# The end of the edge blocks of a graph layer: own rows, last messages, node weights and first nodes placed anew

## The diff under test

Five things are moved or cut. The own rows are added one slice at a time during the last three pairs, which are written out instead of looped on VectorE. The aggregation of block 159 moves behind the second of four outputs of block 160's second layer; block 160's messages are formed and split in halves. The node weights' remainders go from VectorE to GpSimd, behind its last gather. The first node group is transposed, rounded and subtracted in two halves (by k), and its first layer may start on the first half. The last node group is 452 columns wide in the first layer instead of 512.

```diff
+NL = NODES - (NODES - 1) // EB * EB
 # GpSimd, after its last gather
+            w_lo(2, e_in[0], KF, *w1["n"])
+            w_lo(3, e_in[1], KH, *w2["n"])
 # TensorE
-            def M1(b, par, kind, first=False, sets=J):
+            def M1(b, par, kind, first=False, n=EB, halves=False):
-                pe.wait_ge(elo_done, b + 1)
+                if halves:
+                    pe.wait_ge(elo_half, 1)
+                else:
+                    pe.wait_ge(elo_done, b + 1)
...
+                        if halves and k == 1 and m == 0:
+                            pe.wait_ge(elo_done, b + 1)
...
             M1(b, 1, "e", n=JL * P)
-            AGG(b - 2, 1, before)
-            M2(b - 1, 0, "e")
-            AGGX(b - 2, 1, more)
+            M2(b - 1, 0, "e", after={1: lambda: AGG(b - 2, 1, before), 2: lambda: AGGX(b - 2, 1, more_1)})
             M2(b, 1, "e", sets=JL)
...
-                    M1(b, b % 2, "n")
+                    M1(b, b % 2, "n", n=EB if g + 1 < GROUPS else NL, halves=g == 0)
 # ScalarE
-            E_HI(BLOCKS, 0)
+            act.wait_ge(m1_done, 4 * BLOCKS - 4)
+            act.wait_ge(tr_half, 1)
+            nc.scalar.copy(eT_hi[0][:, 0, :], eT[:, 0, :]).then_inc(ehi_half, 1)
+            act.wait_ge(tr_done, BLOCKS + 1)
+            nc.scalar.copy(eT_hi[0][:, 1, :], eT[:, 1, :]).then_inc(ehi_done, 1)
 # VectorE
+            def OWN(g, sums):
+                dve.wait_ge(own_in, 16 * (P // Q) ** 2)
+                dve.wait_ge(added, sums)
+                c = slice(g * S, (g + 1) * S)
+                nc.vector.tensor_tensor(acc[:, c, :], acc[:, c, :], h_own[:, c, :], ALU.add).then_inc(own_added, 1)
 # in a pair
                 SEL(b - 1, 0)
+                if own > 0:
+                    dve.wait_ge(addedx, ...)
+                    OWN(own - 1, b - 2)
                 PRE(b - 1, i + 1, 0)
...
                 SEL(b, 1)
+                if 0 < own < GROUPS:
+                    dve.wait_ge(addedx, ...)
+                    OWN(own, b)
                 PRE(b, i + 1, 1)
 # the last pairs
-            with dve.Fori(0, LOOP - 1) as i:
+            with dve.Fori(0, LOOP - 3) as i:
                 two(i)
-            two(LOOP - 1, last=True)
+            two(LOOP - 3, own=1)
+            two(LOOP - 2, own=3)
+            two(LOOP - 1, own=5, last=True)
 # behind the last pair
+            PRE(b - 1, b // 2, 0, halves=(0,))
+            ADD(b - 2, 1, w_1, own=GROUPS)
+            ADDX(b - 2, 1, w_1)
             SEL(b, 1)
-            next_w = windows(b - 1)
-            for g in range(GROUPS):
-                c = slice(g * S, (g + 1) * S)
-                nc.vector.tensor_tensor(acc[:, c, :], acc[:, c, :], h_own[:, c, :], ALU.add).then_inc(own_added, 1)
-            PRE(b - 1, b // 2, 0)
-            MSG_REST(b - 1, 0, J)
+            w_0 = windows(b - 1)
+            MSG_REST(b - 1, 0, 0, 2)
+            w_1 = windows(b)
+            PRE(b - 1, b // 2, 0, halves=(1,))
...
-            MSG_REST(b, 1, JL)
-            ADD(b - 1, 0, next_w)
-            w_lo(2, e_in[0], KF, *w1["n"])
-            w = windows(b)
-            ADD(b, 1, w)
+            MSG_REST(b - 1, 0, 2, 2)
+            MSG_REST(b, 1, 0, JL)
+            ADD(b - 1, 0, w_0)
+            ADD(b, 1, w_1)
...
-            NODE_TR(0)
-            E_LO(BLOCKS, 0)
-            w_lo(3, e_in[1], KH, *w2["n"])
+            for k, done in ((0, tr_half), (1, tr_done)):
+                nc.vector.transpose(eT[:, k, :].rearrange("p (w r) -> p w r", r=Q),
+                                    acc[:, 0:S, k * Q:(k + 1) * Q]).then_inc(done, 1)
+            dve.wait_ge(ehi_half, 1)
+            nc.vector.tensor_tensor(eT_lo[0][:, 0, :], eT[:, 0, :], eT_hi[0][:, 0, :].bitcast(F32),
+                                    ALU.subtract).then_inc(elo_half, 1)
+            dve.wait_ge(ehi_done, BLOCKS + 1)
+            nc.vector.tensor_tensor(eT_lo[0][:, 1, :], eT[:, 1, :], eT_hi[0][:, 1, :].bitcast(F32),
+                                    ALU.subtract).then_inc(elo_done, 1)
```

More of the change, by code:

```diff
@@ L211, in gnn_program @@
         ehi_done = sem("ehi_done")
+        tr_half = sem("tr_half")
+        ehi_half = sem("ehi_half")
+        elo_half = sem("elo_half")
         elo_done = sem("elo_done")
@@ L418, in index_T @@
                     last.then_inc(done, 1)
-            def M1(b, par, kind, first=False, sets=J):
+            def M1(b, par, kind, first=False, n=EB, halves=False):
                 hi, lo = w1[kind]
-                n = sets * P
-                pe.wait_ge(elo_done, b + 1)
+                if halves:
+                    pe.wait_ge(elo_half, 1)
+                else:
+                    pe.wait_ge(elo_done, b + 1)
                 for m in range(KH):
@@ L437, in M1, with M2 @@
                     last.then_inc(m1_done, 1)
-            def M2(b, par, kind, first=False, sets=J, after_one=None):
+            def M2(b, par, kind, first=False, sets=J, after={}):
                 hi, lo = w2[kind]
@@ L452, in M2 @@
                     last.then_inc(m2_done, 1 if j + 1 < sets else 1 + J - sets)
-                    if j == 0 and after_one is not None:
-                        after_one()
+                    if j in after:
+                        after[j]()
             extra = pe.alloc_register("pe_further_windows")
@@ L529, in rest @@
                         AGGX(b - 1, 0, more_0)
-                M2(b, 1, "e", after_one=rest)
+                M2(b, 1, "e", after={0: rest})
             b = BLOCKS - 1
-            more, before = further(b - 2), so_far()
-            M1(b, 1, "e", sets=JL)
-            AGG(b - 2, 1, before)
-            M2(b - 1, 0, "e")
-            AGGX(b - 2, 1, more)
+            more_1, more_0, more_last, before = further(b - 2), further(b - 1), further(b), so_far()
+            M1(b, 1, "e", n=JL * P)
+            M2(b - 1, 0, "e", after={1: lambda: AGG(b - 2, 1, before), 2: lambda: AGGX(b - 2, 1, more_1)})
             M2(b, 1, "e", sets=JL)
[L539 to L542, removed]
+            AGG(b - 1, 0, so_far())
+            AGGX(b - 1, 0, more_0)
+            AGG(b, 1, so_far(), JL)
+            AGGX(b, 1, more_last, JL)
             pe.wait_ge(wlo_done, 3)
@@ L584, in E_HI, with HIDDEN @@
                 nc.scalar.copy(eT_hi[par][:, :, :], eT[:, :, :]).then_inc(ehi_done, 1)
-            def HIDDEN(b, par, kind, first=0, chunks=range(KH), sets=J):
+            def HIDDEN(b, par, kind, first=0, chunks=range(KH), n=EB):
                 if not first:
@@ L675, in _ @@
             act.dma_start(staged(e_in[1], KH), Wn2.rearrange("(k p) h -> p k h", p=P)).then_inc(WN2_IN, 16)
-            HIDDEN(b + 1, 1, "e", sets=JL)
+            HIDDEN(b + 1, 1, "e", n=JL * P)
             act.wait_ge(own_in, 16 * (P // Q) ** 2)
@@ L687, in _ @@
                     E_HI(BLOCKS + g + 1, (g + 1) % 2)
-                HIDDEN(BLOCKS + g, g % 2, "n")
+                HIDDEN(BLOCKS + g, g % 2, "n", n=EB if g + 1 < GROUPS else NL)
         @block.vector
@@ L712, in index_float @@
                                              table.rearrange("b c (s g) -> b c g s", s=Q))
[L714 to L718, removed]
             def TR(b, half, par):
@@ L742, in NODE_TR, with HID_LO @@
                                     ).then_inc(tr_done, 1)
-            def HID_LO(b, par, first=False, chunks=range(KH), sets=J):
+            def HID_LO(b, par, first=False, chunks=range(KH), n=EB):
                 for m in chunks:
@@ L748, in HID_LO, with PRE @@
                         dve.wait_ge(m2_done, 4 * b - 4)
-                    n = sets * P
                     nc.vector.tensor_tensor(hid_lo[par][:, m, 0:n], hid[m][:, 0:n],
                                             hid_hi[par][:, m, 0:n].bitcast(F32), ALU.subtract).then_inc(hlo_done, 1)
-            def PRE(b, half, par):
-                for q in range(2):
+            def PRE(b, half, par, halves=range(2)):
+                for q in halves:
                     dve.wait_ge(m2_done, 4 * b + 2 * q + 2)
@@ L759, in PRE, with MSG_REST @@
                                             ALU.add).then_inc(pre_done, 1)
-            def MSG_REST(b, par, sets):
-                dve.wait_ge(mhi_done, 2 * b + 2)
+            def MSG_REST(b, par, first_set=0, sets=J):
+                n = 2 if first_set + sets > J // 2 or b == BLOCKS - 1 else 1
+                by = 2 if sets == J or b == BLOCKS - 1 else 1
+                dve.wait_ge(mhi_done, 2 * b + n)
                 m, top = msg[par], msg_top[par]
+                s = slice(first_set, first_set + sets)
                 for c, done in ((0, mmid_done), (1, mlo_done)):
                     if c == 1:
-                        dve.wait_ge(mmid_done, 2 * b + 2)
-                    nc.vector.tensor_tensor(m[:, 0:sets, c + 1, :], m[:, 0:sets, c, :], top[:, 0:sets, c, :],
-                                            ALU.subtract).then_inc(done, 2)
+                        dve.wait_ge(mmid_done, 2 * b + n)
```

(81 more changed lines are left out.)

## The program it belongs to

```python
def reference(x, src, dst, edge, We1, be1, We2, be2, Wn1, bn1, Wn2, bn2, eps):
    mlp2 = lambda x, W1, b1, W2, b2: jax.nn.relu(x @ W1 + b1) @ W2 + b2
    h = jnp.maximum(_layernorm(x, axis=-1), 0.0)            # 2500 x 256
    e = mlp2(edge, We1, be1, We2, be2)                      # 82500 x 256, hidden 512
    msg = jax.nn.relu(h[src] + e)
    out_h = jax.ops.segment_sum(msg, dst, num_segments=2500)
    return x + mlp2((1.0 + eps[0]) * h + out_h, Wn1, bn1, Wn2, bn2)
```

## Baseline

| what | value |
|---|---|
| time, median of 3 | 2029.21 us (2028.44 to 2029.98) |
| profiled execution, its own time | 2028.67 us |
| its span in the profile | 2026.8 us |
| TensorE busy | 97% of the span |
| VectorE busy | 80% of the span |
| share of TensorE in the chain that ended last | 95% |
| granted TensorE clock, 1900 to 1925 us / 1950 to 1966 us / 1980 to 1991 us | 1.00 / 0.55 / 1.00 |
| TensorE's busy time, 1950 to 1966 us | 5.26 of 16.00 us |
| first-layer matmul of a node group in the chain, at full clock | 0.23 to 0.24 us each |
| splitting pass over 128 x 1024 messages (L768) | 1.21 us |
| GpSimd's subtraction for an edge weight (L379), two of them | 2.36 and 2.38 us |

### One profiled run, no edit

One profiled execution on the slowest core, in us unless ns is written; L12 is line 12 of the kernel. 1 busy time (PEld: TensorE's weight loads), 2 busy tenths in 40 slices (PEclk: granted clock), 3 DMA queues, 4 the chain that ended last, 5 costly groups with the idle time before them and its releaser, 6 DMA issues.

```text
span 2026.8 us, 46174 instructions
## 1 busy us (share of the span) xinstructions
PE 1975.7 (97%) x14584; PEld 1752.0 (86%) x14585; DVE 1620.2 (80%) x2412; ACT 1170.4 (58%) x1847; POOL 836.3 (41%) x828
## 2 busy tenths in 40 slices
PE   5899999999999999999999999999999999999979
PEld 4788888888888888888888888888888888888868
DVE  9788788788788878878888887887887888788775
ACT  4565565556556556656655655655665565565544
POOL 4444444444444444434444444443444444444310
PEclk8899999999999999999999999999999999999979
DMA  7456555445444444544544444444454444444322
GB/s 180 104 105 110 96 100 96 83 83 97 89 83 95 90 84 87 96 85 87 95 87 83 92 94 83 92 92 85 85 95 89 83 97 90 83 89 95 67 63 81
DMA packets 396737, 186.03 MB, mean 92 GB/s; under 512 B 363684, under 2 KB 375024, under 8 KB 396722
## 3 DMA queue, kind: packets, MB, share of 16 engines
q1 hardware_dynamic: 362962, 99.03, 27.1%
q0 software_dynamic: 31104, 84.98, 18.7%
q10 hardware_dynamic: 2656, 1.84, 0.4%
HBM read 177.95 MB, written 5.19 MB: 90 GB/s over the span
## 4 chain that ended last, share of the span: by engine, by line
PE 95%; DVE 2%; SPq 1%; ACT 1%; issue 1%; DMA 0%; DVEq 0%; ACTq 0%
PE psM L448 16%; PE psM L449 15%; PE psM L450 15%; PE psH L433 11%; PE psH L435 11%; PE psH L434 11%; PE psT L433 4%; PE psT L435 4%; PE psT L434 4%; PE psA L463 2%; PE psT L463 1%; DVE xh L891 1%; DMA xh<-in_x_dram 0%; DVE acc L990 0%; SPq L278 0%
## 5 line engine op out<-in xcount | busy, mean ns | idle before, releaser
L371 POOL DMA_INDIRECT hg<-h_rows,idx_now x648 | 784.3, 1210 | 285.2 <-issue 157.6
L448 PE MATMUL psM<-w2e_hi,hid_hi 128*128 128x256 f32 x2580 | 733.9, 284 | 8.0 <-DVE pre L758 8.0
L449 PE MATMUL psM<-w2e_lo,hid_hi 128*128 128x256 f32 x2580 | 725.3, 281 | 0.0
L450 PE MATMUL psM<-w2e_hi,hid_lo 128*128 128x256 f32 x2580 | 725.2, 281 | 0.0
L604 ACT ACTIVATE msg<-pre 128x512 f32<-128x512 f32 x322 | 203.8, 633 | 680.5 <-DVE pre L758 680.5
L448 PEld LDWEIGHTS psM<-w2e_hi,hid_hi 128*128 128x128 f32 x2580 | 487.9, 189 | 25.5 <-issue 21.7
L449 PEld LDWEIGHTS psM<-w2e_lo,hid_hi 128*128 128x128 f32 x2580 | 487.9, 189 | 3.4
L450 PEld LDWEIGHTS psM<-w2e_hi,hid_lo 128*128 128x128 f32 x2580 | 488.0, 189 | 0.0
L758 DVE TENSOR_TENSOR pre<-psM,hg 128x512 f32<-128x512 f32 x322 | 221.9, 690 | 251.7 <-PE psM L450 251.2
L768 DVE TENSOR_TENSOR msg<-msg 128x1024 f32<-128x1024 f32 x324 | 392.1, 1210 | 30.5 <-ACT msg L604 2.3
L433 PE MATMUL psH<-eT_hi,w1e_hi 128*128 128x512 f32 x972 | 387.5, 399 | 13.4 <-DVE eT_lo L733 12.9
(11 more groups left out here) (120 smaller groups left out, 1984.5 us busy)
## 6 DMA issues: line engine op xcount, KB each, us to landing
e_in<-in_edge_attr_dram SPq DMA_DIRECT2D x644, 128.0 KB, 3.8
hg<-h_rows,idx_now POOLq DMA_INDIRECT x648, 4.2
h_rows<-h_sb SPq DMA_DIRECT2D x5, 512.0 KB, 3.0
h_sb<-xh SPq DMA_DIRECT2D x16, 160.0 KB, 5.2
out_dram<-pre SPq DMA_DIRECT2D x9, 256.0 KB, 2.1
xh<-in_x_dram SPq DMA_DIRECT2D x4, 512.0 KB, 7.0
hg<-in_x_dram SPq DMA_DIRECT2D x4, 512.0 KB, 4.3
hg<-in_L_gnn_We_dram ACTq DMA_DIRECT2D x4, 128.0 KB, 2.7
```

Of the source, the lines that this page charges most:

```text
L371: pool.indirect_dma_start(out=hg[par][:, j, :], out_offset=None, in_=htab, in_offset=bass.IndirectOffsetOnAxis(ap=idx_now[par][:, j:j + 1] ...
L448: nc.tensor.matmul(ps, hid_hi[par][:, k, c], hi[:, k, :], start=(k == 0), stop=False)
L449: nc.tensor.matmul(ps, hid_hi[par][:, k, c], lo[:, k, :], start=False, stop=False)
L450: last = nc.tensor.matmul(ps, hid_lo[par][:, k, c], hi[:, k, :], start=False, stop=(k == KH - 1))
```

## Forecast, written ahead of the run

TensorE was taken as the bound nearly everywhere, VectorE's chain between last edges and first nodes; node work about 9 us earlier plus 0.65 us from the narrower group made 9.7 us: 2019.5 us, between 2016.5 and 2022.5.

## Timing with the edit

The kernel needs nearly the same time, 0.23% less.

| what | before | after |
|---|---|---|
| time, median | 2029.21 us | 2024.4 us (17 runs, 2022.9 to 2026.6) |
| ratio to before, 95% interval | | 0.9977 [0.9970, 0.9984] |
| profiled execution, its own time / its span | 2028.67 / 2026.8 us | 2023.40 / 2021.3 us |
| TensorE busy, 1950 to 1966 us | 5.26 of 16.00 us | 7.31 of 16.00 us |
| granted TensorE clock, 1950 to 1966 us | 0.55 | 0.68 |

The change made the kernel faster, by about half of the 9.7 us that was forecast, and the time lies above the forecast's range. The answers to the earlier trace rows and to the five additions of the earlier trace rows are on VectorE's timeline of the kernel after. The columns are as before: start, duration, operation, idle time before it.

The account below looks back on a forecast made before the run.

Parts of the forecast that it names:

- the adds would be free in the pairs: Last pairs: the five own-row adds, 5.77 us of VectorE's time, were expected nearly free ahead of the PREs there.
- The feared way to a slower end: Last pairs: each add delays PRE, TensorE waits 1.2 us, then runs slow; 15 us lost, 2034.5 us; chance of slower 0.02.
- block 160's second layer would run without the first aggregation's wait: Last full block: its second layer no longer stands behind that 1.56 us TensorE wait, nor the slow clock following it.
- the end of block 160's second PRE: Last full block on VectorE: this PRE half was to end at 1948 us instead of 1951.7, gaining 4 us.
- the terms behind that PRE: Before node work: half split 1.2 us less, weight subtraction 1.23, window loads about 0.8, first group's preparation 3.7 to about 2.
- whether GpSimd would end in time: After its last gather at 1944 us: GpSimd's subtractions, 2.4 us each, end near 1949 us, before they are wanted.
- about 0.8 us of window loads off the chain: VectorE behind the second PRE: these loads leave the chain together with one weight subtraction of 1.23 us.
- The tail: Node work to the end: TensorE stays busy as before, cold clock included; the narrower last group saves 0.65 us.

## Afterwards

### Why the change gave half of the forecast

**The main cause.** The kernel went from 2029.21 to 2024.4 us because VectorE's chain between the last edges and the first node matmul became about 5 us shorter (22.79 us from block 161's first matmul to the first node matmul, instead of 27.96). The five own-row additions, 5.8 us of that chain, moved into the last pairs, where VectorE has room. Put back alone, they brought the kernel to 2029.68 us, level with before. The rest of the change hardly showed in the end, largely because moving the weight subtractions to GpSimd held VectorE up: two masked additions of 0.28 us took 2.28 and 2.39 us beside GpSimd's two subtractions and ended with them. With GpSimd only writing zeros at that place the additions took 0.28 us and the node work started 2.8 us sooner.

**That the adds would be free in the pairs** was right. The trace after has an addition ahead of five PREs, VectorE's idle time before the block's second PRE shrinks, in one case from 1.06 us to nothing, and TensorE waits nowhere between 1800 and 1937 us. The feared way to a slower end, each addition delaying TensorE and costing it the clock, didn't happen: the granted clock there was 1.00. Right too was that block 160's second layer would run without the first aggregation's wait and the slow clock behind it: from 1942 to 1946 us the granted clock was 0.65 before and is 1.00 now.

**The step that failed** is the end of block 160's second PRE, which the forecast put at 1948 us instead of 1951.7, a gain of 4 us. It came at 1952.2 us. Behind block 161's first matmul that is 15.1 us, and in the kernel before it was 15.2, so this step gained nothing, and about 3.7 us were missing at that point. The forecast let the PRE wait for block 160's second layer; in the trace that layer ended at 1946.3 us, and the PRE began 5.2 us later, when VectorE came to it. From the PRE's end to the first node matmul the forecast had 7.5 us (1948 to 1955.5), and the trace shows 7.7. So the terms behind that PRE (the halved split, the weight subtraction gone from the chain, the first nodes in halves) were sized well together, and practically the whole error lies in front of it.

**What stood there instead.** The forecast checked whether GpSimd would end in time (it did, at 1949.3 us, long before 1959.9) and put the cost of its subtractions for VectorE at nothing. The first node matmul came 22.79 us behind block 161's first matmul where the forecast had 18.94. Of these 3.85 us, 2.8 are the hold, by the run in which GpSimd wrote without reading. The additions lose 4.1 us in it. Less reaches the end because without the hold VectorE is idle for 1.20 us ahead of the first half's split, while its sequencer loads window numbers (1944.7 to 1945.8 us). In the changed kernel these loads ran beside the held addition (1945.31 to 1946.51 us).

Four runs tie the hold to GpSimd's reading and to VectorE's operations with two SBUF inputs. With GpSimd only writing, the additions took 0.28 us and the kernel 2020.8 us. With the subtractions back on VectorE they took 0.28 us and the kernel 2022.4 us. With each subtraction cut into eight pieces they took 0.44 and 0.49 us and the kernel 2022.3 us, and a PRE beside the pieces, with one SBUF input, kept its 0.69 us. With the weights moved to GpSimd in the kernel before, and nothing else changed, a selection took 5.48 us instead of 0.28 and the kernel became slower, 2033.2 us: by itself that part of the change is a loss of about 4 us.

The Trainium skill, page "SBUF — State Buffer", section "Who interferes with whom", says that a VectorE instruction with two SBUF inputs contends with a GpSimd instruction that reads SBUF, and not with one that only writes it. The runs agree on both halves: 2.28 us beside the subtraction, 0.28 us beside the memset. The same page of the Trainium skill, section "SBUF: two separate sides", says that whichever of two such instructions starts first has the shared port pair for its whole instruction while the other fully blocks. In the changed kernel GpSimd's subtraction began first (1944.61 against 1944.82 us), and by that rule the additions are held as long as the subtractions last, which is what the trace shows. The eight pieces agree in that the wait shrank with the instruction, from about 2 to 0.2 us. The run with the own rows put back agrees too: an addition that began at 1945.13 us, ahead of the subtraction at 1945.28, took 0.29 us, and the next, from 1945.33 us, took 2.43. The run with the weights alone on GpSimd does not fit as its records stand: the selection of 5.48 us begins at 1943.5 us, ahead of the first subtraction at 1944.02, and was held by both.

**What is left of the gap**, about 1 us, is not settled by a run. Two things show in the trace of the run in which GpSimd only wrote. The forecast took about 0.8 us of window loads off the chain; block 161's now stand ahead of block 160's second PRE, and VectorE is idle for 0.57 us there, as in the changed kernel. And the split of the first half begins 0.3 us after the window loads in front of it are through (1945.8 to 1946.13 us), because ScalarE's relu of that half stands behind its rounding of the second weight, which waits 0.94 us for the weight's transfer. By these rows, putting the relu ahead of the rounding would give some 0.3 us at most, an estimate; it wasn't tried.

**The tail** came out close to the forecast: the last group's first layer has 452 columns and matmuls 0.20 to 0.21 us apart instead of 0.23. From the first node matmul to the last one's end the trace takes 57.4 us (1959.87 to 2017.28) instead of 58.3 (1964.52 to 2022.86). The narrower group gives 0.65 us of these 0.9. At the start there are six slow matmuls, 0.42 to 0.43 us apart, where there had been nine, which makes the first group's layer and the one behind it 0.56 us shorter (12.61 instead of 13.17). Against that the second layers of the nodes took 0.3 us longer in all (28.6 instead of 28.3); why is not known.

### What to carry to other kernels

Before work is moved to GpSimd because it is idle, look at what VectorE runs in that stretch: if the moved operation reads SBUF, each VectorE operation with two SBUF inputs may last as long as it does, and a 0.28 us operation can become one of 2.4 us. On a chain that VectorE sets, taking an operation out of it can pay in full, as the own rows did (6.1 us for 5.8 us of additions), if there is a stretch where VectorE waits and another engine sets the pace; that stretch is found by the idle times in front of VectorE's operations and by a list of TensorE's waits that stays empty.

### What the runs showed of the hardware

- A VectorE operation can be held by two GpSimd instructions in a row: in the kernel before with only the weights moved to GpSimd, the selection that took 5.48 us came through only behind both subtractions (1944.02 to 1948.78 us). Its record begins at about 1943.5 us, ahead of GpSimd's, so these records don't tell which of the two had started first.
- GpSimd's subtraction in eight pieces of 128 columns, next to VectorE, took 4.38 and 4.59 us against 2.40 and 2.37 in one. The trace tells the two parts of that apart. Beside VectorE's PREs (1949.69 to 1950.71 us), which have one SBUF input, the pieces began 0.41 to 0.42 us apart, and beside its splits of the messages (1947.63 to 1949.25 and 1951.08 to 1953.82 us), which have two, mostly 0.86 to 0.87 us apart. So GpSimd is held by VectorE as well. Eight pieces at 0.42 us would make 3.4 us: of the 2 us that the cutting cost, about half is the pieces' own price and half is waiting, an estimate from these rows.
- VectorE's sequencer went on loading window numbers (1945.31 to 1946.51 us) while the engine was held in an addition.
